# Attention scores from packed rows in two halves of the matmul array, on eight cores of a Trainium2 chip

## What was changed

The 48 rows of a head stand without gaps in one half of the partitions: side 0 is partitions 0 to 63, side 1 is 64 to 127. Eight heads of a sequence (half 0 or 1) lie on side (b + half) mod 2. A scan contracts 48 rows and a main product 50, where they contracted 123 and 125. The rows of a sequence come in two sets of three DMAs, one for each half, each with a semaphore of its own; the four sequences have row and gate buffers of their own, where three were shared in turn. The query rows need no zeros, so the fills by ScalarE go, and GpSimd fills the key rows with ones in four fills of half the size. The zero products go from 4 steps of 8 products to 22 steps of 2. The order lists of all engines are new.

```diff
-SCAN_ROWS = 123
+SCAN_ROWS = 6 * HD
 SHIFT_ROWS = 2
 MAIN_ROWS = SCAN_ROWS + SHIFT_ROWS
-PADS_ON_ACT = (0, 1)
-DEPTH = 3
-WARM_PRODUCTS, WARM_COLS = 8, 256
+WARM_PRODUCTS, WARM_COLS = 2, 256
-ROW_LOADS = ((0, 3, 0, 8, 2), (1, 2, 2, 8, 1), (2, 1, 4, 16, 1))
+SIDES = 2
+SIDE = P // SIDES
+ROW_LOADS = ((0, 3, 0), (1, 2, 1), (2, 1, 4 * HD + 1))
+def side_of(b, half):
+    return slice(SIDE * ((b + half) % SIDES), SIDE * ((b + half) % SIDES + 1))
...
-        rows = [sb(f"rows{i}", [P, 2, H, S], BF16) for i in range(DEPTH)]
+        rows = [sb(f"rows{i}", [P, 2, HALF_HEADS, S], BF16) for i in range(B)]
...
+                    held = rows[b][side_of(b, s // HALF_HEADS)]
                     dst = a_fill("main", b, s)
                     for t in range(T):
-                        last = mm(dst[:, t * S:(t + 1) * S], krows[b % DEPTH][0:MAIN_ROWS, s, t * P:(t + 1) * P],
-                                  qrows[b % DEPTH][0:MAIN_ROWS, s, :], start=True, stop=True)
+                        last = mm(dst[:, t * S:(t + 1) * S], held[0:MAIN_ROWS, 1, s % HALF_HEADS, t * P:(t + 1) * P],
+                                  held[0:MAIN_ROWS, 0, s % HALF_HEADS, :], start=True, stop=True)
...
-                    if s == 0:
-                        pe.wait_ge(rows_loaded[b], 16 * ROW_DMAS)
+                    if s % HALF_HEADS == 0:
+                        pe.wait_ge(rows_loaded[b][s // HALF_HEADS], 16 * len(ROW_LOADS))
+                    held = rows[b][side_of(b, s // HALF_HEADS)]
                     dst = v_fill("scan", b, s)
                     for t in range(T):
-                        last = mm(dst[:, t * S:(t + 1) * S], qrows[b % DEPTH][0:SCAN_ROWS, s, t * P:(t + 1) * P],
-                                  krows[b % DEPTH][0:SCAN_ROWS, s, :], start=True, stop=True)
+                        last = mm(dst[:, t * S:(t + 1) * S], held[0:SCAN_ROWS, 0, s % HALF_HEADS, t * P:(t + 1) * P],
+                                  held[0:SCAN_ROWS, 1, s % HALF_HEADS, :], start=True, stop=True)
...
-                    i, m = index
-                    g.memset(rows[i][:, m, :, :].bitcast(F32), TWO_ONES if m else 0.0).then_inc(rows_padded[i], 1)
+                    (b,) = index
+                    g.memset(rows[b][:, 1, :, :].bitcast(F32), TWO_ONES).then_inc(rows_padded[b], 1)
```

The lists, a stretch of TensorE's from each (sequences 1 and 2). In the whole list a scan and a main product stand side by side at 41 places before and at 58 after:

```diff
-scan.1.15 pv.0.1 scan.2.0 main.1.0 scan.2.1 main.1.1 up.21 max.1.1 main.1.2 main.1.3 scan.2.2 up.22 scan.2.3
-down.13 scan.2.4 down.14 main.1.4 scan.2.5 main.1.5 up.23 scan.2.6 scan.2.7 down.15 main.1.6 main.1.7 out.0
+main.0.14 main.0.15 scan.1.14 down.13 scan.1.15 up.20 scan.2.0 max.1.1 pv.0.1 scan.2.1 main.1.0 scan.2.2
+main.1.1 up.21 main.1.2 scan.2.3 main.1.3 scan.2.4 up.22 down.14 scan.2.5 main.1.4 scan.2.6 main.1.5 down.15
+main.1.6 scan.2.7 scan.2.8 main.1.7 up.23 main.1.8 scan.2.9 main.1.9 max.2.0 pv.1.0 main.1.10 scan.2.10
```

The start of the lists of ScalarE and GpSimd:

```diff
-pad.0.1 moment.0 pad.0.0 xn.0 xnT.0 vg.0 round.0 gap_tanh.0 moment.1 tanh.0 round.1 xn.1 round.2 gates_b.0.3
+moment.0 xn.0 xnT.0 vg.0 round.0 gap_tanh.0 moment.1 tanh.0 round.1 tanh.1 xn.1 gates_b.0.3 xnT.1 parts.0.1
...
-pad.1.0 rstd.0 xnT_low.0 rstd.1 split.1 split.2 xnT_low.1 pad.1.1 rstd.2 split.3 split.4 parts.1.0 xnT_low.2
+pad.1 pad.3 rstd.0 xnT_low.0 rstd.1 split.1 xnT_low.1 split.2 rstd.2 split.3 pad.0 parts.1.0 split.4 parts.1.2
```

More of the change, by code:

```diff
@@ L68 @@
 BLOCKS = P // BLOCK
-ROW_LOADS = ((0, 3, 0, 8, 2), (1, 2, 2, 8, 1), (2, 1, 4, 16, 1))
-ROW_DMAS = sum(load[4] for load in ROW_LOADS)
+SIDES = 2
[3 more added lines that the diff above has]
+    return slice(SIDE * ((b + half) % SIDES), SIDE * ((b + half) % SIDES + 1))
 SHIFT_ON_SP = (1,)
@@ L105 @@
 PE_ORDER = """
[L106 to L110, removed]
@@ L111 @@
-rope.3.0 up.15 scan.1.1 main.0.6 max.0.1 main.0.7 up.16 rope.3.1 scan.1.2 pv.0.0 scan.1.3 scan.1.4 up.17 vg.3
-scan.1.5 scan.1.6 main.0.8 up.18 scan.1.7 main.0.9 main.0.10 scan.1.8 down.10 max.1.0 main.0.11 down.11 scan.1.9
-scan.1.10 main.0.12 up.19 main.0.13 scan.1.11 scan.1.12 main.0.14 up.20 scan.1.13 main.0.15 scan.1.14 down.12
-scan.1.15 pv.0.1 scan.2.0 main.1.0 scan.2.1 main.1.1 up.21 max.1.1 main.1.2 main.1.3 scan.2.2 up.22 scan.2.3
-down.13 scan.2.4 down.14 main.1.4 scan.2.5 main.1.5 up.23 scan.2.6 scan.2.7 down.15 main.1.6 main.1.7 out.0
@@ L116 @@
[L116 to L125, removed]
+warm.0 warm.1 warm.2 warm.3 warm.4 warm.5 warm.6 warm.7 warm.8 warm.9 warm.12 warm.10 warm.13 warm.11 xnT.0
@@ new lines @@
+warm.14 warm.15 vg.0 warm.16 rope.0.0 warm.17 rope.0.1 up.0 up.1 gates_b.0.3 xnT.1 up.2 gates_b.0.0 vg.1 up.3
+rope.1.0 rope.1.1 gates_b.0.1 gates_b.0.4 up.4 gates_b.0.2 up.5 xnT.2 up.6 warm.18 warm.19 up.7 rope.2.0 up.8
+up.9 rope.2.1 scan.0.0 up.10 scan.0.1 up.11 scan.0.2 warm.20 scan.0.3 xnT.3 warm.21 down.0 scan.0.4 up.12
+scan.0.5 down.1 scan.0.6 vg.2 scan.0.7 scan.0.8 up.13 scan.0.9 down.2 max.0.0 down.3 scan.0.10 scan.0.11 up.14
+down.4 rope.3.0 rope.3.1 down.5 scan.0.12 main.0.0 down.6 scan.0.13 main.0.1 main.0.2 scan.0.14 up.15 scan.0.15
@@ new lines @@
+main.0.3 down.7 main.0.4 scan.1.0 up.16 scan.1.1 main.0.5 main.0.6 max.0.1 down.8 down.9 scan.1.2 scan.1.3 vg.3
+main.0.7 scan.1.4 up.17 scan.1.5 scan.1.6 pv.0.0 scan.1.7 scan.1.8 main.0.8 main.0.9 up.18 scan.1.9 main.0.10
+scan.1.10 main.0.11 down.10 down.11 max.1.0 down.12 main.0.12 scan.1.11 main.0.13 scan.1.12 up.19 scan.1.13
+main.0.14 main.0.15 scan.1.14 down.13 scan.1.15 up.20 scan.2.0 max.1.1 pv.0.1 scan.2.1 main.1.0 scan.2.2
+main.1.1 up.21 main.1.2 scan.2.3 main.1.3 scan.2.4 up.22 down.14 scan.2.5 main.1.4 scan.2.6 main.1.5 down.15
@@ new lines @@
+down.16 main.1.6 scan.2.7 scan.2.8 main.1.7 up.23 main.1.8 scan.2.9 main.1.9 max.2.0 pv.1.0 main.1.10 scan.2.10
+main.1.11 out.0 down.17 main.1.12 scan.2.11 up.24 scan.2.12 main.1.13 scan.2.13 main.1.14 up.25 scan.2.14
+main.1.15 down.18 scan.2.15 down.19 main.2.0 scan.3.0 main.2.1 up.26 max.2.1 main.2.2 scan.3.1 main.2.3 pv.1.1
+main.2.4 scan.3.2 main.2.5 up.27 scan.3.3 main.2.6 scan.3.4 main.2.7 up.28 scan.3.5 outT.0 pv.2.0 main.2.8
+main.2.9 scan.3.6 scan.3.7 up.29 down.20 main.2.10 scan.3.8 max.3.0 up.30 down.21 wo.0 main.2.11 scan.3.9
@@ new lines @@
+main.2.12 up.31 down.22 scan.3.10 main.2.13 out.1 up.32 main.2.14 down.23 up.33 scan.3.11 main.2.15 scan.3.12
+main.3.0 up.34 down.24 main.3.1 scan.3.13 main.3.2 pv.2.1 main.3.3 scan.3.14 main.3.4 up.35 scan.3.15 main.3.5
+main.3.6 down.25 down.26 max.3.1 down.27 main.3.7 down.28 up.36 up.37 outT.1 pv.3.0 main.3.8 main.3.9 up.38
+out.2 main.3.10 down.29 wo.1 main.3.11 main.3.12 up.39 down.30 main.3.13 down.31 main.3.14 down.32 main.3.15
+down.33 down.34 pv.3.1 outT.2 down.35 out.3 down.36 down.37 wo.2 outT.3 down.38 down.39 wo.3
@@ new lines @@
+round.2 round.3 parts.0.3 gates_b.0.0 moment.2 vg.1 tanh.2 round.4 tanh.3 xn.2 gates_b.0.1 gap_tanh.1 tanh.4
+gates_b.0.4 parts.1.1 gates_b.0.2 tanh.5 xnT.2 parts.1.3 tanh.6 tanh.7 tanh.8 tanh.9 moment.3 tanh.10 xn.3
+tanh.11 xnT.3 parts.2.1 tanh.12 vg.2 parts.2.3 tanh.13 max.0.0 send_shift.0.0.0 tanh.14 main.0.0 main.0.1
+gap_tanh.2 main.0.2 main.0.3 tanh.15 main.0.4 tanh.16 max.0.1 main.0.5 main.0.6 send_shift.0.1.0 vg.3 main.0.7
+tanh.17 main.0.8 main.0.9 tanh.18 heads_t.0.0 main.0.10 main.0.11 max.1.0 main.0.12 main.0.13 parts.3.1
@@ new lines @@
+send_shift.1.0.0 main.0.14 main.0.15 tanh.19 parts.3.3 max.1.1 tanh.20 main.1.0 main.1.1 tanh.21 main.1.2
+main.1.3 send_shift.1.1.0 main.1.4 main.1.5 tanh.22 main.1.6 main.1.7 heads_t.0.1 tanh.23 main.1.8 max.2.0
+main.1.9 send_shift.2.0.0 main.1.10 heads_t.1.0 main.1.11 main.1.12 main.1.13 tanh.24 main.1.14 gap_tanh.3
+tanh.25 main.1.15 main.2.0 main.2.1 tanh.26 max.2.1 main.2.2 send_shift.2.1.0 main.2.3 main.2.4 main.2.5
+heads_t.1.1 main.2.6 main.2.7 tanh.27 tanh.28 outT.0 main.2.8 tanh.29 max.3.0 main.2.9 tanh.30 main.2.10
@@ L144 @@
+main.2.11 send_shift.3.0.0 tanh.31 main.2.12 heads_t.2.0 main.2.13 tanh.32 main.2.14 main.2.15 main.3.0 tanh.33
+main.3.1 tanh.34 main.3.2 main.3.3 main.3.4 heads_t.2.1 main.3.5 tanh.35 main.3.6 max.3.1 main.3.7
+send_shift.3.1.0 tanh.36 outT.1 tanh.37 main.3.8 main.3.9 tanh.38 main.3.10 main.3.11 main.3.12 tanh.39
+main.3.13 heads_t.3.0 main.3.14 main.3.15 heads_t.3.1 outT.2 outT.3
 """
 DVE_ORDER = """
-norm.0.0 norm.0.1 gating.0.0 gating.0.1 split.0 gating.0.2 gating.0.3 norm.1.0 norm.1.1 gating.0.4 rope.0.0
@@ L148 @@
[L148 to L162, removed]
@@ L163 @@
-hidden_u.33 wo.0 act.34 out.2 hidden_u.34 act.35 hidden_u.35 y.2 act.36 act.37 wo.1 hidden_u.36 act.38
-hidden_u.37 out.3 act.39 hidden_u.38 hidden_u.39 wo.2 wo.3 y.3
+norm.0.0 norm.0.1 gating.0.0 gating.0.1 gating.0.2 split.0 gating.0.3 gating.0.4 norm.1.0 norm.1.1 gating.0.5
+gating.0.6 rope.0.0 norm.2.0 rope.0.1 hidden_u.0 hidden_u.1 parts.0.0 parts.0.2 norm.2.1 parts.0.4 rope.1.0
+gating.1.0 hidden_u.2 rope.1.1 hidden_u.3 gating.1.1 gating.1.2 gating.1.3 hidden_u.4 norm.3.0 hidden_u.5
+gating.1.4 hidden_u.6 hidden_u.7 rope.2.0 gating.1.5 norm.3.1 gating.1.6 hidden_u.8 hidden_u.9 rope.2.1 scan.0.0
@@ new lines @@
```

(75 more changed lines are left out.)

## What the kernel has to compute

```python
# x: (32, 256, 128) f32; 16 heads of 8 dims; 16 experts (hidden 64), top 2; shared expert (hidden 256)
xn = _layernorm(x)
q, k, v = rope(xn @ wq.T), rope(xn @ wk.T), xn @ wv.T
probs = softmax(q @ k.T / sqrt(8))                  # per sequence and head, 256 x 256
attn = (probs @ v) @ wo.T
gates = softmax(xn @ Wg.T); scores, inds = top_k(gates, 2); scores /= scores.sum()
y_sel = expert_e(xn) = (silu(xn @ We_gate.T) * (xn @ We_up.T)) @ We_down.T   # for the chosen two
shared = sigmoid(xn @ Wsg.T) * ((silu(xn @ Ws_gate.T) * (xn @ Ws_up.T)) @ Ws_down.T)
out = x + attn + sum(y_sel * scores) + shared
```

## Where the time went without the edit

| | |
|---|---|
| time, median of 3 runs | 126.88 us (126.86 to 127.02) |
| the profiled execution: time, span of its slowest core | 126.69 us, 125.1 us |
| spans of the 8 cores | 123.5 to 125.1 us |
| TensorE matmul (PE) busy | 118.2 us, 95% |
| TensorE weight load (PEld) busy | 99.9 us, 80% |
| VectorE (DVE) busy | 94.7 us, 76% |
| ScalarE (ACT) busy | 79.2 us, 63% |
| GpSimd (POOL) busy | 56.3 us, 45% |

### Profiler output for the unedited kernel

One profiled execution on the slowest core, in us unless ns is written; L12 is line 12 of the kernel. 1 busy time (PEld: TensorE's weight loads), 2 busy tenths in 40 slices (PEclk: granted clock), 3 DMA queues, 4 the chain that ended last, 5 costly groups with the idle time before them and its releaser, 6 DMA issues.

```text
span 125.1 us, 3251 instructions; the slowest of 8 cores (123.5 to 125.1 us)
## 1 busy us (share of the span) xinstructions
PE 118.2 (95%) x1136; PEld 99.9 (80%) x1136; DVE 94.7 (76%) x259; ACT 79.2 (63%) x198; POOL 56.3 (45%) x73
## 2 busy tenths in 40 slices
PE   6956999999999999999999999999999999999990
PEld 4746879899879896889599779869599698797890
DVE  6248679689999999999989889997987736243252
ACT  7963699893258953478485647868476677587210
POOL 6220839999998910926940000008930000943140
PEclk9997799999999999999999999999999999999999
DMA  4899604086281198083023810970000098001011
GB/s 69 156 254 321 233 0 127 10 210 167 71 179 16 47 256 201 9 186 76 0 74 85 199 37 0 236 149 0 3 7 7 12 242 174 0 0 45 5 42 42
DMA packets 7676, 12.34 MB, mean 99 GB/s; under 512 B 1644, under 2 KB 5868, under 8 KB 6892
## 3 DMA queue, kind: packets, MB, share of 16 engines
q1 hardware_dynamic: 7404, 12.10, 39.0%
q10 hardware_dynamic: 256, 0.03, 0.2%
HBM read 9.91 MB, written 2.15 MB: 96 GB/s over the span
## 4 chain that ended last, share of the span: by engine, by line
PE 82%; DVE 8%; ACT 7%; issue 1%; DVEq 0%
PE gu_bank L433 22%; PE y_bank L585 12%; PE pv_bank L529 12%; PE a_bank L494 12%; PE v_bank L504 11%; PE v_bank L433 3%; ACT rows L646 3%; DVE neg_max L854 3%; PE a_bank L483 3%; PE a_bank L471 2%; PE v_bank L558 1%; PE v_bank L541 1%; DVE hidden L879 1%; DVE rope_s L840 1%; ACT L597 1%; PE a_bank L450 1%
## 5 line engine op out<-in xcount | busy, mean ns | idle before, releaser
L956 POOL TENSOR_TENSOR hidden<-hidden,gates_b 128x256 f32<-128x256 f32 x40 | 28.1, 731 | 43.1 <-DMA gates_b<-gates_dram 35.7
L697 ACT ACTIVATE probs<-a_bank 128x512 f32<-128x512 f32 x64 | 36.4, 595 | 13.7 <-PE a_bank L494 12.5
L854 DVE TENSOR_REDUCE neg_max<-v_bank 128x2 f32<-128x512 f32 x64 | 42.2, 685 | 3.0 <-PE v_bank L504 2.8
L433 PE MATMUL gu_bank<-xnT_high,weights_high 128*128 128x256 f32 x80 | 25.8, 323 | 1.2 <-DVE weights_low L406 1.0
L585 PE MATMUL y_bank<-const,hidden 128*128 128x128 f32 x160 | 23.3, 274 | 0.0
L433 PE MATMUL gu_bank<-xnT_low,weights_high 128*128 128x256 f32 x80 | 23.1, 289 | 0.0
L433 PE MATMUL gu_bank<-xnT_high,weights_low 128*128 128x256 f32 x80 | 23.0, 288 | 0.0
L504 PE MATMUL v_bank<-rows 123*128 123x256 bf16 x128 | 22.8, 274 | 0.1
L494 PE MATMUL a_bank<-rows 125*128 125x256 bf16 x128 | 22.2, 273 | 0.0
L585 PEld LDWEIGHTS y_bank<-const,hidden 128*128 128x128 f32 x160 | 20.5, 191 | 0.4
L433 PEld LDWEIGHTS gu_bank<-xnT_high,weights_high 128*128 128x128 f32 x80 | 15.6, 195 | 2.4 <-issue 2.1
(11 more groups left out here) (85 smaller groups left out, 157.0 us busy)
## 6 DMA issues: line engine op xcount, KB each, us to landing
gates_b<-gates_dram SPq DMA_DIRECT2D x6, 576.0 KB, 7.7
const<-consts SPq DMA_DIRECT2D x6, 256.0 KB, 7.9
parts_dram<-parts SPq DMA_DIRECT2D x4, 384.0 KB, 3.6
rows<-parts_dram SPq DMA_DIRECT2D x8, 192.0 KB
rows<-parts_dram SPq DMA_DIRECT2D x4, 256.0 KB
const<-consts SPq DMA_DIRECT2D x1, 704.0 KB, 8.5
rows<-parts_dram SPq DMA_DIRECT2D x4, 128.0 KB
out<-xin SPq DMA_DIRECT2D x4, 128.0 KB, 1.7
```

The lines of the kernel that those rows point to most:

```text
L433: last = mm(dst, w[i], x_parts[j], start=(n == 0), stop=(n == len(PASSES) - 1))
L697: act_fn(probs[:, n % PB, :, :], src[:, :].rearrange("p (t s) -> p t s", t=T), ACT.Exp, scale=SCALE).then_inc(a_free, 1)
L854: v.tensor_reduce(neg_max[:, half, at, :], src[:, :].rearrange("p (t k) -> p t k", t=T), AX_X, ALU.max, negate=True).then_inc(v_free, 1)
L956: g.tensor_tensor(at, at, gates_b[b % DEPTH][:, min(ch, PAIRS), :], ALU.mult).then_inc(hidden_done, 1)
```

## On the chip

The kernel now needs 3.6% more time.

The changed kernel took 131.59 us (131.51 to 131.70, 4 runs) against 126.95 us for the kernel before on the same chip: slower, ratio 1.0362, 95% interval 1.0341 to 1.0383. The forecast was 121.5 us.

The account below looks back on a forecast made before the run. The prediction took TensorE to bound the kernel. Its terms, -6.4 (running together) - 0.8 (start) + 0.8 (zero products) + 1 (VectorE), gave -5.4 us and so 121.5 us, 8 in 10 between 118.0 and 125.0.

Parts of the forecast that it names:

- TensorE bounds the kernel: Whole kernel: TensorE is busy 118.2 of 125.1 us and holds 82% of the chain of waits.
- fewer contraction rows cost or gain nothing: Scans and main products: fewer rows alone leave each of 256 matmuls at 0.11 us, as the same 256 columns pass.
- scans and main products in opposite halves run together: TensorE's list: each of 58 places with scan and main product side by side hides one 0.11 us matmul, 6.4 us less.
- the start gains 0.8 us: Start: without ScalarE's fill, which lasts to 5.93 us while `xn`'s input is ready at 5.11 us, 0.8 us less.
- The zero products, 0.8 us: Start: 16 zero products now behind the first transpose cost up to 1.8 us; 0.8 us more was taken.
- VectorE gives back 1 us: From 40 to 60 us VectorE is busy 19.80 of 20 us, so faster TensorE waits for banks; 1 us more.
- The strongest way to the other side: Both halves write all 128 output columns; if they therefore do not run together, about 127.9 us; slower had chance 0.12.

## Looking back

### Why the prediction was wrong

The main cause of the measured outcome is a cost that the prediction did not have at all: switching TensorE between products in half the array and products in the whole of it. Scans and main products stand scattered between expert, rope and transpose products, with 48 places where TensorE's list goes in and 52 where it comes out (ten more touch `pv`, whose edges cost the same in both kernels). With the kernel before cut to half the contraction rows and nothing else changed, the time rose from 126.9 to 140.1 us. In the changed kernel the switches cost 13.7 us and running side by side saved 8.4 us, measured on one core each of the changed kernel and of a kernel with the same lists on the full array, which took 128.8 us where the changed one took 131.6. The Trainium skill, "TensorEngine Tiling (Array Packing)", Key Properties, states that a change of the tiling mode drains TensorE: "Mode switching requires drain". The traces agree in that starts are late at such a change, 0.21 us into a block where 0.11 to 0.12 is usual and 0.20 us out of it, and that the weight load begins with the first product there instead of one product ahead.

Point by point:

- **That TensorE bounds the kernel** was right. From 40 to 60 us it was busy 20.00 of 20 us before, and when the contraction of scans and main products was cut to one half of the array, the 14.2 us that the gaps between its products grew by came through in the spans (138 us for 124 on cores at full clock).
- **That fewer contraction rows cost or gain nothing** was the step that failed. It was reasoned from the columns alone: the same 256 columns pass, so the same 0.11 us. The spacing within a block is indeed unchanged (0.11 us), but not that at its edges.
- **That scans and main products in opposite halves run together** was right. They start within 0.01 us of each other. The size was forecast as 58 places at one hidden product each, 6.4 us; it was 8.4 us. The steps beside each other in opposite halves make 41 separate pairs, and in a pair both products of the second step can run beside both of the first: 82 products at most, and 74 start within 0.05 us of the one before. So the count of pairs was too high and the count of products in a pair too low. Putting neighbours mostly in the same half made the changed kernel 5.9 us slower.
- **That the start gains 0.8 us** without ScalarE's fills was right within 0.2: on core 3 the first transpose starts at 6.73 us instead of 7.33, the first scan at 28.7 instead of 29.4 (eight other products had also moved behind it, and four zero products ahead of it).
- **The zero products, 0.8 us**: eight of them fall between 24.6 and 32.6 us, where TensorE had no gap otherwise, at 0.11 us each 0.9 us. This agrees with the estimate but was not isolated; four of them are part of the 1.3 us by which the new lists on the full array are longer from the first scan to the last product than the kernel before. What the zero products do for the clock was not forecast: in the kernel before the slowest core had a stretch at the lower clock and its first scan 1.2 us late, in four executions of the changed one no core was below 0.997. Whether the new zero products did that is not shown.
- **VectorE gives back 1 us**: nothing of this came, as TensorE became slower and not faster; VectorE's waits for scans went from 2.8 to 7.6 us. The limit is real, though. When the down steps were moved out from between scans, products started 8.8 us behind their usual spacing, 5.4 us of it in waits for VectorE (0.68 us for each maximum) and ScalarE (0.60 us for each exponential), and the time was 138.6 us.
- **The strongest way to the other side** was put as "the halves do not run together", 127.9 us. They do, and yet the time is 131.6 us. A warning stood in the trace of before: `pv`, whose products stand in four column groups, is entered after 0.20 us and left after 0.31 us (the products before and after it in the list), where other neighbours are 0.11 or 0.12 us apart. The prediction read the 0.06 us within `pv` and not its two edges.

What stays open: whether packing and loads by halves cost or gain anything by themselves. No wait in the changed kernel's trace points to them, and no run took them alone. Open is also what a switch spends its time on. The late weight load alone is not it: with the same lists on the full array the load begins as late, 4 or 5 ns ahead, at 19 of the 47 places in, all behind an `up` product, and products there start 0.12 us apart as elsewhere.

### What to carry to other kernels

Packing small contractions into halves of the matmul array pays for the products that run side by side and costs at each edge between half-array and full-array work: here 0.14 us for a switch against 0.11 us for a hidden product. So count the edges in TensorE's list before the pairs, and if the reader of the results (here 0.68 us for each scan, two banks) wants other work in between, the blocks stay short. Compare cores at the same granted clock: the slowest core of the run with opposite halves in the old list was at 0.987, and its time put the gain at 4.5 us, where the other cores show 5.7. When an order list is tested alone, look first for idle time that the test itself brought in: a fill in the wrong place of GpSimd's list made that run say 131.3 us, and 128.8 once moved.
